# Recommendation tower, first block: spread ids copied to SBUF as floats, other tables looked up whole, other places for the turned chunks

### What is the reference?

```python
e = jnp.stack([tbl_0[ids[:, 0]], ..., tbl_25[ids[:, 25]]], axis=1)      # 2048 x 26 x 128
combined = concatenate((dense[:, None, :], e), axis=1)                  # 2048 x 27 x 128
interactions = einsum('bfd,bgd->bfg', combined, combined)
z = concatenate((dense, interactions[:, iu, ju]), axis=1)               # iu, ju = triu_indices(27, k=1)
h = concatenate([z, dense], axis=1)                                     # 2048 x 607
h = maximum(h @ W_top1 + b_top1, 0)                                     # 512
h = maximum(h @ W_top2 + b_top2, 0)                                     # 256
y = h @ W_top3
```

### What does the change do?

Five things are changed, all in the first block or just behind it.

1. ScalarE copies each table's spread ids from PSUM into `wanted[v]` in SBUF, as floats (`copy_first_ids`), and `one_hot(0)` to `one_hot(7)` read them there. The spreads of tables 4 to 7 stand behind lookup 0.
2. The two memsets of `diag` stand ahead of `one_hot(0)`.
3. `WHOLE_FIRST` is (0, 2, 4, 6) in place of (1, 3, 5, 7), with ScalarE's and VectorE's orders to match.
4. The turned chunks 0 to 4 of tile 0 stand behind lookups 2, 3, 5, 6 and 7, in place of 1 to 5.
5. SP's loads of wanted ids for lookups 8 to 14 wait for `one_hot(0)` to `one_hot(6)`, since they go to the same buffers; and `empty_lookup(8)` waits for the second parts, not for the padding.

```diff
-WHOLE_FIRST = (1, 3, 5, 7)
+WHOLE_FIRST = (0, 2, 4, 6)
+TURN_AFTER = {2: 0, 3: 1, 5: 2, 6: 3, 7: 4}
...
             def load_wanted(v):
-                if v >= NS + WANTED:
+                if v >= WANTED:
                     sp.wait_ge(onehot_ready, v - WANTED + 1)
...
+            def copy_first_ids(v):
+                act.wait_ge(first_ids_spread, v // 2 * 2 + 2)
+                nc.scalar.activation(wanted[v][0:CP, :].bitcast(F32), spread_ids(v), ACT.Copy)\
+                    .then_inc(first_wanted_ready, 1)
...
                 if v == NS:
-                    act.wait_ge(pads_ready, FEAT_TILES)
+                    for k in range(NS):
+                        act.wait_ge(lo_ready[k], 1)
...
-            round_table(0)
-            round_table(2)
+            for v in range(4):
+                copy_first_ids(v)
+            round_table(1)
             empty_lookup(0)
-            round_table(1)
+            round_table(3)
+            for v in range(4, 6):
+                copy_first_ids(v)
             empty_lookup(1)
-            round_table(4)
+            for v in range(6, NS):
+                copy_first_ids(v)
             empty_lookup(2)
             empty_turn(0, 0)
-            round_table(3)
+            round_table(5)
             empty_lookup(3)
+            empty_turn(0, 1)
+            round_table(0)
             place_dense(0)
-            round_table(6)
             empty_lookup(4)
-            empty_turn(0, 1)
-            round_table(5)
+            round_table(7)
             empty_lookup(5)
             empty_turn(0, 2)
+            round_table(2)
             empty_lookup(6)
             empty_turn(0, 3)
-            round_table(7)
+            round_table(4)
             empty_lookup(7)
             empty_turn(0, 4)
+            round_table(6)
...
                 if v < NS:
-                    dve.wait_ge(first_ids_spread, v // 2 * 2 + 2)
-                    wants = spread_ids(v)
+                    dve.wait_ge(first_wanted_ready, v + 1)
+                    wants = wanted[v][0:CP, :].bitcast(F32)
...
+            for i in range(2):
+                nc.vector.memset(diag[i][:, :], 0.0).then_inc(diag_ready, 1)
             dve.wait_ge(row_no_ready, 1)
             for k in range(NS):
                 one_hot(k)
                 if k not in WHOLE_FIRST:
                     second_part(k)
-            second_part(1)
+            second_part(0)
             one_hot(NS)
-            second_part(3)
-            second_part(5)
-            second_part(7)
+            second_part(2)
+            second_part(4)
+            second_part(6)
...
-            for i in range(2):
-                nc.vector.memset(diag[i][:, :], 0.0).then_inc(diag_ready, 1)
...
-            for k in range(NS):
-                nc.tensor.matmul(spread_ids(k), ident[0:NS, k:k + 1].broadcast_to([NS, CP]), first_ids_f[:, :],
-                                 start=True, stop=True).then_inc(first_ids_spread, 1)
             pe.wait_ge(pads_ready, 2)
+            for k in range(4):
+                spread(k)
             for k in range(NS):
                 look_up(k)
-                if 1 <= k <= NC:
-                    turn_rows(0, k - 1)
+                if k == 0:
+                    for i in range(4, NS):
+                        spread(i)
+                if k in TURN_AFTER:
+                    turn_rows(0, TURN_AFTER[k])
```

More of the change, by code:

```diff
@@ L132, in tower_program @@
         first_ids_spread = sem("first_ids_spread")
+        first_wanted_ready = sem("first_wanted_ready")
         raw_in = [sem(f"raw_in{i}") for i in range(NS)]
@@ L491, in _, with spread @@
         def _(pe):
+            def spread(k):
+                nc.tensor.matmul(spread_ids(k), ident[0:NS, k:k + 1].broadcast_to([NS, CP]), first_ids_f[:, :],
+                                 start=True, stop=True).then_inc(first_ids_spread, 1)
             def look_up(v):
```

### What did one profiled run look like?

How to read it: one execution, slowest core, us unless ns; L and a number is a source line. 1 busy time by engine, 2 the same in 40 slices (tenths; PEclk the granted TensorE clock), 3 DMA queues, 4 the chain that set the end, 5 groups by cost and what they waited for, 6 DMA issues and landing times.

```text
span 404.0 us, 8455 instructions
## 1 busy us (share of the span) xinstructions
PE 389.2 (96%) x3264; PEld 376.1 (93%) x3264; DVE 250.6 (62%) x683; ACT 221.8 (55%) x465; POOL 279.4 (69%) x296
## 2 busy tenths in 40 slices
PE   6978879999999999999999999999999999999998
PEld 4867779999999999999999999999999999999896
DVE  5899878568395737749375756739474765913421
ACT  2354177647464555737554664746455673756462
POOL 6777877777777777777777777777777777774000
PEclk9999989999999999999999999999999999999999
DMA  8996234323332332333333233333343222221000
GB/s 185 265 287 161 67 74 97 80 75 82 76 78 78 86 80 73 85 80 78 68 87 80 80 84 77 80 80 74 81 84 80 60 53 60 54 54 40 2 2 0
DMA packets 24596, 33.98 MB, mean 84 GB/s; under 512 B 8590, under 2 KB 18342, under 8 KB 24557
## 3 DMA queue, kind: packets, MB, share of 16 engines
q0 software_dynamic: 9216, 18.89, 19.4%
q1 hardware_dynamic: 13260, 14.41, 14.7%
q10 hardware_dynamic: 2080, 0.15, 0.5%
HBM read 33.41 MB, written 0.01 MB: 83 GB/s over the span
## 4 chain that ended last, share of the span: by engine, by line
PE 91%; DVE 4%; ACT 3%; issue 2%; DVEq 0%
PE look L511 29%; PE prod L541 26%; PE mlp L559 10%; PE turn L522 8%; PE mlp L570 6%; PE mlp L561 3%; PE mlp L506 3%; DVE onehot L400 2%; PE mlp L578 2%; PE prod L585 2%; ACT feats L293 1%; PE mlp L551 1%; ACT diag L308 1%; DVE table_lo L406 1%; PE prod L631 1%
## 5 line engine op out<-in xcount | busy, mean ns | idle before, releaser
L271 POOL DMA_INDIRECT rows<-in_tbl,ids x288 | 278.5, 967 | 89.2 <-issue 85.7
L308 ACT ACTIVATE diag<-prod 27x216 f32<-27x216 f32 x256 | 87.5, 342 | 139.8 <-PE prod L541 131.5
L400 DVE TENSOR_SCALAR onehot<-wanted,row_no 125x256 fp32r<-125x256 int32 x462 | 144.3, 383 | 13.1 <-PE look L511 13.1
L511 PE MATMUL look<-onehot,table_hi 125*128 125x256 f32 x494 | 128.3, 297 | 3.0 <-DVE onehot L400 2.7
L511 PE MATMUL look<-onehot,table_lo 125*128 125x256 f32 x494 | 123.1, 286 | 0.0
L541 PE MATMUL prod<-feats 128*123 128x108 f32 x1024 | 119.8, 270 | 2.2 <-ACT feats L293 2.2
L541 PEld LDWEIGHTS prod<-feats 128*123 128x123 f32 x1024 | 115.3, 188 | 3.2 <-ACT feats L293 3.0
L511 PEld LDWEIGHTS look<-onehot,table_hi 125*128 125x128 f32 x494 | 96.3, 195 | 4.3 <-issue 4.2
L428 DVE TENSOR_SCALAR h<-mlp,b_sb 128x128 f32<-128x128 f32 x86 | 24.9, 345 | 118.3 <-PE mlp L561 73.9
L511 PEld LDWEIGHTS look<-onehot,table_lo 125*128 125x128 f32 x494 | 96.6, 196 | 0.0
L293 ACT ACTIVATE feats<-turn 128x512 f32<-128x512 f32 (+1 forms) x80 | 78.3, 1019 | 1.1
(11 more groups left out here) (52 smaller groups left out, 145.8 us busy)
## 6 DMA issues: line engine op xcount, KB each, us to landing
wanted<-in_small_ids SPq DMA_DIRECT2D x56, 128.0 KB, 3.3
rows<-in_tbl,ids POOLq DMA_INDIRECT x288
feats<-in_tbl SPq DMA_DIRECT2D x7, 448.0 KB
dense<-in_dense_rows SPq DMA_DIRECT2D x16, 64.0 KB, 3.4
w_sb<-in_w_pairs SPq DMA_DIRECT2D x1, 702.0 KB
table<-in_tbl SPq DMA_DIRECT2D x1, 560.0 KB
w_sb<-in_w SPq DMA_DIRECT2D x1, 512.0 KB
feats<-in_tbl SPq DMA_DIRECT2D x7, 52.0 KB
```

The source lines that it names most:

```text
L271: gp.indirect_dma_start(rows[:, q % SLOTS_OF_ROWS, f * D:(f + 1) * D], None, large_tables[g + f], bass.IndirectOffsetOnAxis(ap=ids[:, t, g ...
L308: last = nc.scalar.activation(diag[t % 2][W * i:W * i + SLOTS, s * SEG_GROUPS * SLOTS:(s + 1) * SEG_GROUPS * SLOTS], prod_part(prod[s % 2] ...
L400: made = nc.vector.tensor_scalar(onehot[v % 2][:, c - row_nos_at(h), :], wants, row_no[:, c:c + 1], None, ALU.is_equal)
L511: last = nc.tensor.matmul(look_bank(v)[:, 0:BS], part_of(part, k)[:, c * D:(c + 1) * D], onehot[v % 2][:, c, :], start=(c == 0 and part is ...
```

### How long did it take before?

| | us |
|---|---|
| median of three runs | 406.02 |
| the profiled execution's own time | 405.83 |
| its span | 404.0 |
| TensorE (PE) busy | 389.2 |
| VectorE (DVE) busy | 250.6 |
| ScalarE (ACT) busy | 221.8 |
| GpSimd (POOL) busy | 279.4 |

### What was expected?

TensorE, full from lookup 9 on, was taken as the bound, with GpSimd's gathers behind it. Shorter lengths to lookup 9 gave 3.6 us, five subtractions 0.3 more: 405.83 - 3.9 = 401.9 us, range 400.2 to 404.8.

### What happened to the run time?

The edit saved 1.2% of the run time.

The changed kernel takes 400.83 us (median of four runs, 399.8 to 400.91), the kernel before 405.9 beside it: a ratio of 0.9876, 95% interval 0.9849 to 0.9904. Measured a second time, the ratio was 0.9864 (0.9841 to 0.9887), at 400.87 us. The forecast was 401.9, the range 400.2 to 404.8. The span of the profiled execution went from 404.0 to 399.0: 5.0 us, 1.1 more than the sum's 3.9.

A forecast was written before the change was run, and what follows sets the result against it.

The forecast's parts named there:

- The bound: TensorE is full from the start of lookup 9 to the end; what moves that start moves the end, 3.9 us earlier.
- Ids in SBUF: First block: one-hot instructions cost 0.31 us from SBUF, 0.39 from PSUM; a ScalarE copy 0.40; `one_hot(0)` begins at 6.0.
- Memsets: VectorE: `diag` memsets take 1.62 us off the list's end and are free at the front, with 1.1 us of cover.
- Lookup 0: TensorE: starts at 8.6, clock rises 4.5 us in, ten slow and six fast passes, ends at 14.6.
- The chain to lookup 7: TensorE and VectorE, first block: lookup 7 ends at 38.9, where it ended at 42.89 before.
- Lookup 9's slow clock: TensorE: idles 2.7 us, then lookup 9 runs slow again, 3.46 us in place of 2.15; counted the same as before.
- The room at the gathers: Tile 2, chunk 2: TensorE's turn can come 4.4 us earlier and no more before waiting for the 48th gather.
- SP's queue and the turns: Loads go out between 31.5 and 38 with about 10 us of cover; turned chunks stand later; no cost from either.
- No gain from the place: Rival: one-hots stay at 0.39 us, five on the path cost 3.2 more, gain 0.7, time 405.1; chance 0.11.
- GpSimd held off by one-hots: Rival: float one-hots in SBUF hold gathers, 5 to 10 us in all; 409.5 at 8 us; chance 0.07.
- The gathers become the bound: Rival: a gain of 5 to 6.5 us, but tile 2's turns wait for rows; 4.4 to 5 kept, 401.1; chance 0.18.
- The clock stays low: Rival: each us of later rise costs half a us; 4 us later gives 403.9; chance 0.14, shared with a small hold.

The follow-up runs named there:

- part 1 alone: Kernel before the change, with only the spread ids copied to SBUF as floats and read there by the one-hots: 404.67 us, ratio 0.9975.
- the second run: The changed kernel measured again with nothing edited: 400.87 us, ratio 0.9864; its traced execution took 400.55 us.
- run 11: No separate run: in "the second run 11 were slow", 11 counts slow passes of lookup 0 in the changed kernel measured again, 400.87 us.
- moved padding: Changed kernel with the padding's memsets and the sum of the dense weights moved behind `one_hot(9)`: 399.02 us, ratio 0.984.
- late gathers: Changed kernel with GpSimd's first gather waiting for `one_hot(0)`: 404.57 us, ratio 0.9973.
- the halved subtractions: Changed kernel with padding and weights' sum behind `one_hot(9)`, and each second part as two subtractions of half length: 398.35 us, ratio 0.9834.

### Why was the prediction right?

- **The bound.** Right: lookup 9 was the mark. It moved 5.3 us, the end 5.0.
- **Ids in SBUF.** Right in price (0.31, 0.39) and in place: about 3 us in the change, shown by taking it back. A copy took 0.386 us, where I had taken 0.40, and `one_hot(0)` began at 5.91 for 6.0.
- **Memsets.** Right: hidden at the front, 1.6 to 1.8 us on the path at the end. "Nothing depends on" ScalarE's wait was right by a margin of 0.05 us before the change; with part 1 alone that path was the last to end. In the changed kernel the copy of lookup 8's result is done at 43.98, far ahead.
- **Lookup 0.** Off in size: I let the clock rise 4.5 us into it, ten slow passes, end 14.6 (ten slow and six fast passes add up to 5.9 us, so 14.5). It rose 3.1 us in, seven slow passes, end 13.6. In the second run 11 were slow and the end was 14.60, as forecast, so this term has an error of 1 us that no working of mine could remove. That the second run took as long (400.55 against 400.79) is its quick lookup 9. In the first trace the term is 1.0 of the 1.5 us by which `one_hot(9)` ended earlier (47.84) than forecast (49.35).
- **The chain to lookup 7.** Forecast 38.9, found 37.64. Beyond the clock's 1.0 that is 0.3; a split lookup takes 1.92 from start to start, not the 2.15 which I had read from lookup 2.
- **Lookup 9's slow clock.** Counting the same again was a guess at one of two outcomes: 0.3 us worse in the first trace, 1.3 better in the second (3.89 against 5.17). So a part of the gain came by luck: 0.7 us in the first trace (1.0 at lookup 0, less the 0.3 here) and 1.3 in the second. Without it the two executions gained 4.3 and 4.0 us, near the 3.9 of the working.
- **The room at the gathers.** The size was wrong twice over: 5.3 us, not 4.4, and the gathers moved too. The 48th started 2.6 us earlier (67.86 to 65.27), 0.5 of it by an earlier first gather (3.34 to 2.85, which varies from run to run) and 2.1 by fewer and shorter holds; in the second run it was 1.6 earlier. So the 5.0 us could be kept. That the gathers are next was right, and shown from both sides (moved padding, late gathers).
- **SP's queue and the turns.** SP issued the pair weights at 31.32 and nobody waited for them; right. For the turns I had written "no cost"; late places are even 0.25 us better in one pair of traces.
- **Rivals.** "No gain from the place" is out. GpSimd held off by one-hots is out: the gathers from 13 to 20 us, beside 16 float one-hots, took 0.94 or 0.95. VectorE lost a little instead (0.31 for 0.26). The Trainium skill ("SBUF — State Buffer", section "Who interferes with whom") would have the two-port mode block one of the two in full; the trace shows no such thing: with two elements at a time, as 0.20 us for 256 suggests, VectorE lost 0.04 to 0.05 us for each instruction and the gathers nothing. For two SBUF inputs the page's rule stands, and the halved subtractions show it. "The gathers become the bound" described the kernel one step further on. "The clock stays low" did not come in the changed kernel's two traces (3.1 and 4.8 us into lookup 0, for the 4.5 assumed); the price of half a us for each us holds, 1.7 us later for 0.84 us more. It did come, and cost 4 us, when the other tables were looked up whole.
- **Not foreseen.** That the choice of tables bears on when the clock rises. I had priced it by its passes alone; with the odd ones whole in the new order, it rose 13 us after the first lookup began.

### What carries over to other kernels?

Find the wait that ends last at the door to the steady part and follow one chain to it through all engines, but give every stretch that starts cold an error of its own: here the same kernel differed by 1.0 us at the end of its first lookup (13.59 and 14.60). Before pushing further, measure the room of the next bound as a distance where it really waits (2.6 us from a gather's start to its turn), and note that VectorE's instructions with two SBUF inputs eat that room: up to 1.2 us for a gather that met a subtraction of 1.2 us, 1.3 to 1.6 at the sum of the weights. And when times fall into groups, look at the mean granted clock of each execution before comparing medians.

### What did the runs show of the hardware?

- Where the first lookup was a float one, TensorE's clock rose 2.9 to 6.0 us after its start, by the length of its sixteen passes in eleven executions. Where the first was a rounded one with a float one right behind it (the kernel before), it rose after about 4.5 us; where four slow spreads stood between the two and 3.0 us of idle time ahead, after 13 us. The spreads brought no rise while they ran: 7.15 us of them 8 rows high, 3.7 us 128 rows high of which 120 were zeros.
- One slow stretch behind the first rise costs this kernel 1.5 us: executions with a mean granted clock of 0.996 take 406.0, those with 1.00 take 404.5.
- Float32 and int32 from SBUF pass VectorE at the same rate: 0.26 us for 256 elements with an operand for each partition, 0.20 with an immediate, and 0.31 beside gathers (0.27 for the same instructions where the gathers begin late).
- A gather that meets a subtraction with two SBUF inputs ends 0.82 us after it (24.89 + 1.21 + 0.82 = 26.92 before the change); of two back-to-back ones it waits for the one only (33.87 to 35.89 in the changed kernel, where the first ends at 35.07 and the next at 36.20). One that meets float one-hots isn't held at all.
